# Prologue of a two-layer adapter kernel: first loads on GpSimd's queue, routing columns inside the W0 loop

**Trace summary.** One profiled execution on the slowest core, in us unless ns is written; L12 is line 12 of the kernel. 1 busy time (PEld: TensorE's weight loads), 2 busy tenths in 40 slices (PEclk: granted clock), 3 DMA queues, 4 the chain that ended last, 5 costly groups with the idle time before them and its releaser, 6 DMA issues.

```text
span 352.5 us, 6465 instructions
## 1 busy us (share of the span) xinstructions
PE 315.6 (90%) x2056; PEld 298.5 (85%) x2056; DVE 245.6 (70%) x496; ACT 150.1 (43%) x317; POOL 89.6 (25%) x61
## 2 busy tenths in 40 slices
PE   0936758969999999999999999999999999999975
PEld 0935658969999999999999899999999999999864
DVE  5923975798766966696678758785878586855554
ACT  5855842674055505550456135612562166203210
POOL 0013630085005600560036102620262025300000
PEclk9978867969999999999999999999999999999989
DMA  7899445720694059605870487037803780040004
GB/s 275 325 284 317 137 134 172 241 66 7 184 319 148 0 166 300 195 0 143 277 236 0 129 278 248 0 110 253 283 10 91 245 304 15 40 198 3 0 37 201
DMA packets 31525, 56.15 MB, mean 159 GB/s; under 512 B 3794, under 2 KB 21075, under 8 KB 31507
## 3 DMA queue, kind: packets, MB, share of 16 engines
q1 hardware_dynamic: 31506, 55.94, 48.2%
HBM read 39.15 MB, written 16.78 MB: 159 GB/s over the span
## 4 chain that ended last, share of the span: by engine, by line
PE 71%; DVE 13%; DMA 5%; ACT 5%; issue 2%; SPq 1%; POOL 1%; DVEq 0%
PE ps_d L316 16%; PE ps_d L318 16%; PE ps_d L317 16%; DMA xraw<-w 4%; PE ps_h L323 4%; PE ps_p L316 3%; PE ps_p L317 2%; PE ps_p L318 2%; DVE k_lo L674 2%; PE ps_t L437 2%; DVE ps_s L869 2%; PE ps_z L323 2%; DVE w1s_lo L674 2%; PE ps_h L325 2%; DMA xraw<-x_in 1%
## 5 line engine op out<-in xcount | busy, mean ns | idle before, releaser
L907 POOL TENSOR_TENSOR xs_lo<-xraw,xs_hi 128x512 fp32r<-128x512 f32 x48 | 67.6, 1418 | 196.6 <-ACT xs_hi L510 196.5
L316 PE MATMUL ps_d<-w1s_hi,a1s_hi 128*128 128x384 f32 (+1 forms) x216 | 73.8, 342 | 9.6 <-DVE w1s_lo L674 9.6
L318 PE MATMUL ps_d<-w1s_hi,a1s_lo 128*128 128x384 f32 (+1 forms) x216 | 71.4, 330 | 0.0
L317 PE MATMUL ps_d<-w1s_lo,a1s_hi 128*128 128x384 f32 (+1 forms) x216 | 71.3, 330 | 0.0
L893 DVE SCALAR_TENSOR_TENSOR xraw<-ps_d,bsum,xraw 128x512 f32<-128x512 f32 x62 | 46.2, 750 | 27.2 <-PE ps_d L318 27.2
L316 PEld LDWEIGHTS ps_d<-w1s_hi,a1s_hi 128*128 128x128 f32 x216 | 42.3, 196 | 10.0 <-issue 8.6
L510 ACT ACTIVATE xs_hi<-xraw 128x512 fp32r<-128x512 f32 x64 | 38.5, 625 | 18.1 <-DMA xraw<-x_in 11.5
L316 PE MATMUL ps_p<-xs_hi,bst_hi 128*128 128x256 f32 x128 | 39.2, 306 | 7.5 <-DVE xs_lo L674 3.6
L317 PEld LDWEIGHTS ps_d<-w1s_lo,a1s_hi 128*128 128x128 f32 x216 | 42.4, 196 | 0.0
L318 PEld LDWEIGHTS ps_d<-w1s_hi,a1s_lo 128*128 128x128 f32 x216 | 42.0, 194 | 0.0
L318 PE MATMUL ps_p<-xs_hi,bst_lo 128*128 128x256 f32 x128 | 37.9, 296 | 0.0
(11 more groups left out here) (154 smaller groups left out, 671.5 us busy)
## 6 DMA issues: line engine op xcount, KB each, us to landing
xraw<-x_in SPq DMA_DIRECT2D x32, 512.0 KB, 5.2
out<-xraw SPq DMA_DIRECT2D x32, 512.0 KB, 3.6
xraw<-w SPq DMA_DIRECT2D x16, 512.0 KB, 6.0
abraw<-ab_tab SPq DMA_DIRECT2D x64, 128.0 KB, 2.1
b0raw<-b_tab SPq DMA_DIRECT2D x64, 64.0 KB, 2.0
b0raw<-a SPq DMA_DIRECT2D x1, 512.0 KB, 3.7
lp<-exp SPq DMA_DIRECT2D x4, 69.0 KB, 7.4
cm<-exp_in SPq DMA_DIRECT2D x1, 144.0 KB, 6.3
```

The lines of the kernel that those rows point to most:

```text
L316: pe.matmul(acc, lh, rh, start=first, stop=False, skip_group_check=True)
L317: pe.matmul(acc, lh, rl, start=False, stop=False, skip_group_check=True)
L318: return pe.matmul(acc, ll, rh, start=False, stop=final, skip_group_check=True)
L907: return pool.tensor_tensor(dst, whole, high.bitcast(F32), ALU.subtract)
```

**Starting point.**

- median of 3 runs: 353.5 us (352.19 to 355.64)
- profiled execution: 354.53 us, span 352.5 us
- PE busy: 315.6 us (90% of the span)
- DVE, ACT, POOL busy: 245.6, 150.1, 89.6 us
- PE busy in 0 to 61 us: 35.8 us
- PE busy in 97 to 350 us: 246.7 of 253 us

**Task.**

```python
def L0_cond(x, A, B, ids):            # 8 adapters, rank 16
    Bx = einsum('bni,bri->bnr', x, B[ids]);  return einsum('bnr,bor->bno', Bx, A[ids])
def L0_ffn(h, W, b, lA, lB, RW, Rb, prior, active):     # 4 active experts of rank 8
    y = einsum('bth,oh->bto', h, W) + b
    z = einsum('bth,erh->bter', h, lA[active])
    contribs = einsum('bter,eor->bteo', z, lB[active]) * 2.0
    logits = (einsum('bth,eh->bte', h, RW) + Rb)[..., active]
    alpha = softmax(log(prior[active] + 1e-12) + logits)
    return y + einsum('bteo,bte->bto', contribs, alpha)
# L1_cond: as L0_cond, 64 adapters.  L1_ffn: as L0_ffn, 4 experts, without prior and router bias
def reference(x, ids0, ids1, ...):    # x is 64 x 64 x 1024, f32
    x = x + L0_ffn(L0_cond(x, A0, B0, ids0), W0, b0, ...)
    return x + L1_ffn(L1_cond(x, A1, B1, ids1), W1, b1, ...)
```

**Change tried.** The four loads of step 0's x and the first three W1 chunks are issued by GpSimd instead of SyncE, with waits on W0's low parts. On SyncE the loads of the experts go between W0's chunks 3 and 4, the gathers of the adapters come in one row, and the identity matrix is loaded behind them. TensorE does two chunks of the routing part in each of the last four turns of the W0 loop, in place of a pass of its own. ScalarE splits all of x's first half before it copies m0. W1's chunk 0 gets its low part on GpSimd, as chunk 5 had. On VectorE the read-out of ps_h and c0's low part go from ahead of W1's chunk 4 to ahead of chunk 7, and the splitting of the expert rows (`experts_high`, `experts_low`) moves ahead of the first step.

```diff
@@ -53,7 +53,8 @@
 SLOTS = 2 * CH
 SPARE = SLOTS - 1
 W1_SLOTS = (4, 5, 6, 7, 4, 5, 6, 4)
-POOL_CHUNK = 5
+POOL_CHUNKS = (0, 5)
+POOL_LOADS = 3
 WIDE = D + FC
 
 WIDE_PARTS = ((slice(0, 384), 0), (slice(768, WIDE), 1), (slice(384, 768), 2))
@@ -154,6 +155,7 @@
         w0_in = [sem(f"w0_in{i}") for i in range(KT)]
         w1_in = [sem(f"w1_in{i}") for i in range(KT)]
         x_in_sem = [sem(f"x_in{i}") for i in range(CH)]
+        x0_in = [sem(f"x0_in{i}") for i in range(CH)]
         gathered = sem("gathered")
         stored = [sem(f"stored{i}") for i in range(CH)]
         init_done = sem("init_done")
@@ -204,6 +206,13 @@
 
             return ps_d + [ps_p, ps_h] if last else ps_d
 
+        def after_split(eng, k):
+
+            if k in POOL_CHUNKS:
+                eng.wait_ge(w1_lo_pool, POOL_CHUNKS.index(k) + 1)
+            else:
+                eng.wait_ge(w1_lo, k + 1 - sum(c < k for c in POOL_CHUNKS))
+
         def after_step(eng, signal, count):
 
             if not (isinstance(count, int) and count == 0):
@@ -237,38 +246,32 @@
 
             sp.dma_start(ids[:], all_ids).then_inc(ids_in, 16)
             sp.dma_start(a0raw, a0).then_inc(a0_in, 16)
-            for k in range(KT):
+            for k in range(4):
                 sp.dma_start(w0raw[k], w0[k]).then_inc(w0_in[k], 16)
             sp.wait_ge(ids_in, 16)
             experts = values(2 * SEQS, EXP, 16)
             for e, n in enumerate(experts):
                 sp.dma_start(exp0_raw[:, e, :], exp0[bass.ds(n, 1)].rearrange("a p n -> p (a n)")
                              ).then_inc(exp0_in, 16)
+            for k in range(4, KT):
+                sp.dma_start(w0raw[k], w0[k]).then_inc(w0_in[k], 16)
             picks = pick(0)
+            sp.wait_ge(a0_lo, 1)
+            gather(picks, range(GROUP))
             sp.dma_start(ident[:], identity).then_inc(ident_in, 16)
-            sp.wait_ge(a0_lo, 1)
-
-            for i in range(CH):
-                gather(picks, range(2 * i, 2 * i + 2))
-                sp.wait_ge(w0_lo, i + 1)
-                load_x(0, 0, i)
             sp.dma_start(mark[:], marks).then_inc(marks_in, 16)
             sp.dma_start(idi[:], id0_row).then_inc(marks_in, 16)
-            for k in range(KT):
-                if W1_SLOTS[k] in W1_SLOTS[:k]:
-
-                    sp.wait_ge(w1_lo, max(j for j in range(k) if W1_SLOTS[j] == W1_SLOTS[k]) + 1)
-                elif W1_SLOTS[k] == SPARE:
+            sp.dma_start(exp1_raw.rearrange("p k c -> p (k c)"), exp1_in).then_inc(exp1_sem, 16)
+            sp.dma_start(bia[:], bias).then_inc(exp1_sem, 16)
+            picks = pick(1)
+            for k in range(POOL_LOADS, KT):
+                if W1_SLOTS[k] == SPARE:
                     sp.wait_ge(m0t_done, 1)
                 else:
-                    sp.wait_ge(w0_lo, W1_SLOTS[k] + 1)
+                    after_split(sp, max(j for j in range(k) if W1_SLOTS[j] == W1_SLOTS[k]))
                 sp.dma_start(w1raw[k], w1[k]).then_inc(w1_in[k], 16)
-                if k == 2:
-                    sp.dma_start(exp1_raw.rearrange("p k c -> p (k c)"), exp1_in).then_inc(exp1_sem, 16)
-                    sp.dma_start(bia[:], bias).then_inc(exp1_sem, 16)
-                    picks = pick(1)
                 if k == 6:
-                    sp.wait_ge(w1_lo, 4)
+                    after_split(sp, W1_SLOTS.index(SPARE))
                     for e, n in enumerate(experts):
                         r0 = E0ROWS[0].start + e * ER
                         sp.dma_start(rows_raw[r0:r0 + ER, :],
@@ -278,9 +281,8 @@
             sp.wait_ge(b_lo, 4)
             sp.wait_ge(a_lo, 1)
             gather(picks, range(GROUP))
-            sp.wait_ge(w1_lo, KT - 1)
-            sp.wait_ge(w1_lo_pool, 1)
             for i in range(CH - 1):
+                after_split(sp, max(k for k in range(KT) if W1_SLOTS[k] == CH + i))
                 load_x(1, 1, i)
             sp.wait_ge(rows_lo, 2)
             load_x(1, 1, CH - 1)
@@ -362,24 +364,22 @@
                 pe.wait_ge(w0_lo, k + 1)
                 for n in (0, 2):
                     mm = wide_product(n, a0s, w0s, k)
+                if k == 4:
+                    pe.wait_ge(small_lo, 1)
+                for f in range(2 * (k - 4), 2 * (k - 3)) if k >= 4 else ():
+                    mm = wide_product(F_PART, a0s, w0s, f)
             mm.then_inc(m0_done, 1)
 
-            pe.wait_ge(m0_copy, 2)
             pe.wait_ge(ident_in, 16)
 
             def turn_m0(k):
                 to = ps_s if k < KT // 2 else ps_t
                 return pe.transpose(to[:, (k % 4) * P:(k % 4 + 1) * P], m0f[:, k * P:(k + 1) * P], ident[:])
 
-            for k in range(6):
-                turn_m0(k)
-            pe.wait_ge(small_lo, 1)
-            for k in range(KT):
-                mm = wide_product(F_PART, a0s, w0s, k)
-            mm.then_inc(m0_done, 1)
-            pe.wait_ge(m0_copy, 3)
-            for k in (6, 7):
-                mm = turn_m0(k)
+            for n in range(3):
+                pe.wait_ge(m0_copy, n + 1)
+                for k in ((0, 1, 2), (6, 7), (3, 4, 5))[n]:
+                    mm = turn_m0(k)
             mm.then_inc(m0t_done, 1)
             project(0, 0)
             project(0, 1)
@@ -412,10 +412,7 @@
                     for k in chunks:
                         if isinstance(g, int) and g == 0 and n == 0:
 
-                            if k == POOL_CHUNK:
-                                pe.wait_ge(w1_lo_pool, 1)
-                            else:
-                                pe.wait_ge(w1_lo, k + 1 - (k > POOL_CHUNK))
+                            after_split(pe, k)
                         mm = wide_product(n, a1s, w1s, k)
                     if k == KT - 1:
                         mm.then_inc(m1_done, 1)
@@ -512,7 +509,10 @@
             def split_x(g, par, half, chunks=range(CH)):
                 n = 2 * g + half
                 for i in chunks:
-                    act.wait_ge(x_in_sem[i], 16 * g + 16)
+                    if isinstance(g, int) and g == 0:
+                        act.wait_ge(x0_in[i], 16)
+                    else:
+                        act.wait_ge(x_in_sem[i], 16 * g)
                     if not (isinstance(n, int) and n == 0):
                         act.wait_ge(x_used, CH * n + (i + 1 - CH))
                     copy(xs[0][:, KC * i:KC * (i + 1), :],
@@ -541,12 +541,13 @@
             act.wait_ge(a0_in, 16)
             copy(a0s[0][:].rearrange("p k n -> p (k n)"), a0raw).then_inc(a0_hi, 1)
             for k in range(KT):
+                if k == 4:
+                    act.wait_ge(exp0_in, 16 * EXP)
+                    copy(exp0s[0].rearrange("p k (e c) -> p e k c", e=EXP), exp0_zl).then_inc(small_hi, 1)
+                    copy(hr_hi[:, :, P:P + LR].rearrange("p k (e r) -> p e k r", e=EXP), exp0_cols
+                         ).then_inc(small_hi, 1)
                 act.wait_ge(w0_in[k], 16)
                 copy(w0s[0][:, k, 0:D], w0raw[k]).then_inc(w0_hi, 1)
-            act.wait_ge(exp0_in, 16 * EXP)
-            copy(exp0s[0].rearrange("p k (e c) -> p e k c", e=EXP), exp0_zl).then_inc(small_hi, 1)
-            copy(hr_hi[:, :, P:P + LR].rearrange("p k (e r) -> p e k r", e=EXP), exp0_cols
-                 ).then_inc(small_hi, 1)
 
             act.wait_ge(bias_step, 1)
             act.activation(cb[:, 1, :], cb[:, 0, :], ACT.Ln).then_inc(ln_done, 1)
@@ -561,45 +562,41 @@
                     copy(f0s[:, 0, :], ps_d[at][:, F_AT:F_AT + FC])
                 copy(m0s[0][:, to], ps_d[at][:, 0:width]).then_inc(m0_hi, 1)
 
-            split_x(0, 0, 0, [0])
+            split_x(0, 0, 0, range(CH))
             act.wait_ge(m0_done, 1)
-            for n in (0, 2):
+            for n in range(3):
                 m0_high(n)
-            act.wait_ge(ln_done, 1)
-            act.activation(ex[:, 0, :], cb[:, 1, :], ACT.Exp)
-            split_x(0, 0, 0, [1])
-            act.wait_ge(m0_done, 2)
-            m0_high(F_PART)
-            split_x(0, 0, 0, [2])
             split_b(0)
-            split_x(0, 0, 0, [3])
             act.wait_ge(m0t_done, 1)
             for h, src in enumerate((ps_s, ps_t)):
                 copy(hr_hi[:, 4 * h:4 * h + 4, 0:P], src[:].rearrange("p (k n) -> p k n", n=P)
                      ).then_inc(m0t_hi, 1)
             for k in range(KT):
-                if k == 1:
+                if k == 2:
                     split_x(0, 0, 1, [0, 1])
-                if k == 2:
-                    split_x(0, 0, 1, [2, 3])
                 if k == 3:
                     act.wait_ge(exp1_sem, 32)
                     copy(exp1_hi, exp1_raw).then_inc(small_hi, 1)
                     copy(hr_hi[:, :, P + LR:P + LR + 1], bia[:, 0, :].rearrange("p (k a) -> p k a", a=1)
                          ).then_inc(small_hi, 1)
+                    split_x(0, 0, 1, [2, 3])
+                if k == 4:
                     split_a(0)
-                if k == 5:
+                if k == 6:
                     c0_high(0)
```

(57 more changed lines are left out.)

**Estimate beforehand.** TensorE being nearly always busy from 61 us, the end of the first `wide` pass (about 60.5 us) was taken to count. Gains 6 + 4 + 1 less 1 gave 10 us off 353.5: about 343.5 us, range 338 to 350.

**After the run.** The kernel now needs 0.71% more time.

| | before | after |
|---|---|---|
| median of 36 runs | 353.94 us (351.35 to 357.65) | 356.68 us (352.98 to 360.83) |
| profiled execution, span | 354.53 us, 352.5 us | 356.07 us, 353.9 us |

The ratio is 1.0071, 95% interval 1.0052 to 1.0089: the change makes the kernel slower by about 2.5 us. The prediction was 343.5 us, with a range of 338 to 350.

The account below looks back on a forecast made before the run.

Parts of the forecast that it names:

- The 6 us at the first projection: Prologue: gathers end some 3 us earlier, so the first projection starts at about 28.5 us instead of 34.63, 6 us gained.
- The identity: Prologue on TensorE: the identity, loaded behind sixteen gathers, holds the turning of m0 to 26 to 27 us.
- x and the folded columns: Prologue: x on GpSimd's queue and routing columns in the W0 loop make m0 ready at 22 us.
- the way to slower: GpSimd issues seven loads slowly, x lands after 35 us and holds m0's copy: about 358 us; chance of slower 0.06.
- The 4 us from the last W1 chunk: VectorE's order: the last W1 chunk leaves near 40 us instead of 54.30, `wide` no longer waits, about 4 us gained.
- 1 us for GpSimd's new subtraction: W1 stage: GpSimd's new subtraction holds up VectorE's, costing perhaps 1 us.
- 1 us for the expert rows: First step: the splitting of the expert rows leaves it, 1 us gained.

**Why the prediction was wrong.**

**The main cause.** The kernel became slower, 356.68 us against 353.94, for two reasons that runs showed apart. The earlier loads, from which most of the gain was to come, gained nearly nothing: W1's first 1.5 MB, now under way early on GpSimd's queue, delayed the gathered adapters, and the first projection started at 34.20 us against 34.63 before, where 28.5 was forecast. And the new order of the W1 stage cost time: GpSimd and VectorE subtract side by side and stand in each other's way, so that VectorE's subtractions ahead of ps_h (the first step's product of adapters) took about 7.9 us longer than undisturbed, against 3.3 before the change, both estimates from rows where GpSimd did not stretch them. With the order of that stage alone put back as it was, they took 4.4 us longer and the kernel 354.27 us (ratio to before 1.0021, 0.9979 to 1.0063), level with before. With the three W1 loads alone issued later, it took 353.51 us (0.9979, 0.9941 to 1.0016). With both and the identity loaded first it took 351.07 us (0.9896, 0.9828 to 0.9964), faster than before.

**The 6 us at the first projection: wrong, the largest miss.** This is the step that failed. The prediction dated the gathered adapters by their issue: sixteen gathers of half a microsecond that begin near 15 us, so they end 3 us earlier and the first projection starts at about 28.5 us. The gain measured there was 0.4 us. The last gather was issued at 23.87 us against 24.96, but it landed at about 32.2 us. The sum had no term for what moves ahead of and beside them: 1.5 MB of W1, issued from 18.15 us on, where before it left from 26.77 us on, behind every gather. From 16 to 24 and from 24 to 32 us the DMA engines were already busy for 81 and 99% before the change, and for 97 and 95% after it; there was little room to fill. When the same three loads were issued at 28.04 us, the gathers were there when ScalarE asked at 28.89 us, and the projection started at 30.96 us instead of 34.20. The Trainium skill states this in "DMA: Bandwidth & Descriptors", section "Issuing engines are not separate DMA queues": transfers started by different engines run on the same 16 DMA engines and interleave. The trace agrees: beside GpSimd's loads 64 KB of identity took 8.1 us and a gather of 128 KB a median of 8.1 us, against 3.8 for such a gather before and 5.0 with the three loads issued later.

**The identity: named, and not the cause by itself.** With the identity matrix TensorE turns m0 (layer 0's adapters times W0). The prediction let it hold that turning to 26 or 27 us. The identity came at 32.4 us, and the chain of waits put 8.13 us down to it. Yet loading it ahead of the gathers moved the projection only from 34.20 to 33.80 us and the end of `wide` (the first step's product with W1) from 63.52 to 63.37: TensorE then turned m0 at 26.14 us and waited 5.44 us for the adapters. The kernel took 356.26 us (ratio to before 1.0024, 0.9985 to 1.0064), a gain of anything from nothing to some 3 us. Two late things stood side by side, and the chain shows the one that came last.

**x and the folded columns: right.** With x on GpSimd's queue and the routing columns in the W0 loop, m0 was to be ready at 22 us, and it ended at 22.5. It was copied only from 26.29 us on, because ScalarE waited 3.28 us for x's third chunk and 1.17 for the fourth before it did so; that order was in the prediction only as the way to slower. That way, with GpSimd issuing its loads slowly while VectorE is busy, did not come about: they took 0.5 to 0.7 us each.

**The 4 us from the last W1 chunk: wrong.** The prediction had it leave near 40 us, since chunk 4's low part no longer stands behind the read-out of ps_h. It left at 52.81, against 54.30 before: SyncE issues it behind the expert rows, whose slot waits for chunk 3's low part, which VectorE finished only at about 50.4 us, and chunk 4's low part itself ended at 51.6. And it had held `wide` for just 0.96 us before. The price of the same reordering was left out: ps_h's read-out now stands behind chunk 6's low part, and from the start of ps_h to the next product takes 7.55 us against 6.38 before.

**1 us for GpSimd's new subtraction: the mechanism right, the stage mis-sized.** The prediction charged 1 us for giving chunk 0's low part to GpSimd. With that put back on VectorE the kernel took 355.14 us (ratio to before 1.0044, 1.0008 to 1.0081), so chunk 0 alone costs 1.0 to 1.5 us, which the intervals can't tell from nothing. What the sum left out is the rest of the order: c0's high part now comes behind chunk 5's, so GpSimd's subtraction of chunk 5 starts at 46.13 us instead of 50.24 and meets the 288-column one of VectorE that stands ahead of ps_h, 2.61 us instead of 0.45. That this one move cost 2 us was read from the two traces and not tried alone; the order as a whole was.

**1 us for the expert rows: neither shown nor refuted.** With them back in the first step the kernel took 357.78 us, 1.1 more by the medians and 0.6 by the ratios to before (1.0087, 1.0053 to 1.0121, against 1.0071, 1.0052 to 1.0089), which the intervals can't tell from nothing.

**What stays open** is how the 2.4 us that the old order won back (1.8 by the ratios) divide between its moves: only chunk 0's place was tried by itself. That they are the price of the two engines' meeting, and not of the read-out's later place, is read from VectorE's rows; of the 4.3 us by which `wide` ended earlier, the read-out accounts for 1.2 and the gathers, which came earlier in that run, for 0.7.

**What to carry to other kernels.**

When transfers already fill a stretch, a load put on another queue takes its time from the others: date a transfer by the bytes issued ahead of and beside it, and keep bulk that is wanted later behind the small pieces that are wanted first. Before relieving VectorE with GpSimd, look which subtractions of the two will then run side by side, above all the short one that ends a wait. And when the chain of waits blames one late transfer, look what else landed at the same moment before moving it.

**What the runs showed of the hardware.**

VectorE and GpSimd don't share evenly. GpSimd's subtraction of 36.53 us ended at 38.93, and VectorE's, begun at 37.42 and lasting 2.59 us, ended at 40.01, 1.08 us later, where it takes 1.22 undisturbed: it did next to nothing in between. The Trainium skill, "SBUF — State Buffer", section "Who interferes with whom", says that a VectorE instruction with two inputs from SBUF contends with a GpSimd instruction that reads SBUF; the trace agrees, and shows the later one almost wholly held. The same section of the Trainium skill says that a reduction never contends on this chip. The trace doesn't contradict it: the two that read ps_h took 1.02 us together both beside a GpSimd subtraction (before the change, at 51.08 us) and with GpSimd idle (after it, at 55.10), though ps_h lies in PSUM, and a reduction of SBUF was not looked at. ScalarE's 1024-column copies took 1.04 to 1.08 us beside GpSimd's work as well.

Very short instructions can be held as long. With the three W1 loads issued later, a 16-column cast of VectorE began 0.1 us after a GpSimd subtraction (33.13 to 35.52 us) and took 2.33 us; with the whole change, where it began ahead of GpSimd's, it took 0.17.

```profile
33.23 2.33 DVE L745 CAST idf<-idi 128x16 f32<-128x16 int32 x1
```

The granted clock of one stretch differs between traces of nearly the same work. From 72 to 84 us it was 0.70 to 0.76 in four of the eight traces, with before at 0.72, and 0.99 or 1.00 in the other four, with after at 1.00. Each trace is one execution of a different kernel, so whether the kernel or the execution decides is not shown. The two profiled spans of before and after differ by 1.4 us where the medians differ by 2.7; a difference of that size read from one profile against another is not yet a finding: from two profiles the expert rows seemed worth 2.6 us, and moving them back alone cost at most some 2.
